# Cross-attention over two layers: keys and turned rows move to another PSUM bank, and small jobs change their piece

**Trace summary.** The page is one execution under the profiler, slowest core; times in us unless marked ns, Lnnn a source line. Parts: engine busy times, 40 slices in busy tenths (PEclk is TensorE's granted clock), DMA queues, the critical chain, the costliest instruction groups (busy, mean ns, idle before and its releaser), DMA issues.

```text
span 1939.7 us, 36380 instructions
## 1 busy us (share of the span) xinstructions
PE 1837.8 (95%) x11521; PEld 1140.2 (59%) x11521; DVE 1356.0 (70%) x1808; ACT 1029.8 (53%) x1762; POOL 570.8 (29%) x1164
## 2 busy tenths in 40 slices
PE   2899999999999999999999999999999999999995
PEld 1565565665665665665665665665665565566551
DVE  4567676776776776776776776777777777677673
ACT  1355555555555555555555555555555555555552
POOL 1222223323323323323323323323332332332321
PEclk7899999999999999999999999999999999999997
DMA  6334534334334334434333333333333333333321
GB/s 244 101 121 157 145 115 130 126 114 131 126 113 131 126 113 131 127 112 134 127 117 130 125 111 121 122 121 108 121 124 106 123 122 105 124 124 110 120 71 35
DMA packets 200892, 235.90 MB, mean 122 GB/s; under 512 B 41707, under 2 KB 176101, under 8 KB 199813
## 3 DMA queue, kind: packets, MB, share of 16 engines
q1 hardware_dynamic: 200836, 235.19, 37.7%
HBM read 101.39 MB, written 22.02 MB: 64 GB/s over the span
## 4 chain that ended last, share of the span: by engine, by line
PE 82%; ACT 6%; DVE 4%; SPq 3%; issue 3%; DMA 2%; POOL 0%; DVEq 0%; ACTq 0%; POOLq 0%
PE pv L750 16%; PE sc L720 13%; PE ms L737 13%; PE job L812 12%; PE job L792 11%; PE job L768 9%; PE job L779 8%; ACT probs L495 3%; DVE mx L608 3%; SPq L293 2%; DMA beta<-in_beta 1%; ACT oraw L503 1%; ACT kf L522 1%; DVE vs L615 1%; ACT yT L550 0%
## 5 line engine op out<-in xcount | busy, mean ns | idle before, releaser
L608 DVE TENSOR_REDUCE mx<-ms 112x2 f32<-112x750 f32 x1024 | 936.5, 936 | 536.3 <-PE ms L737 533.5
L495 ACT ACTIVATE probs<-sc 125x896 f32<-125x896 f32 x768 | 705.6, 919 | 512.8 <-PE sc L720 509.3
L737 PE MATMUL ms<-ks,qs 96*112 96x375 bf16 x2048 | 507.6, 329 | 45.4 <-DVE mx L608 26.8
L720 PE MATMUL sc<-qs,ks 99*125 99x448 bf16 x1536 | 428.4, 360 | 20.6 <-ACT probs L495 10.5
L737 PEld LDWEIGHTS ms<-ks,qs 96*112 96x112 bf16 x2048 | 249.1, 130 | 223.4 <-issue 64.5
L750 PE MATMUL pv<-probs,vs 125*32 125x448 f32 x3072 | 319.1, 549 | 0.0
L720 PEld LDWEIGHTS sc<-qs,ks 99*125 99x125 bf16 x1536 | 188.9, 137 | 199.4 <-ACT probs L495 94.3
L792 PE MATMUL job<-wo,on 128*112 128x512 f32 x512 | 254.0, 599 | 5.7 <-POOL on L437 5.7
L812 PE MATMUL job<-xT,wq 128*128 128x112 f32 x2048 | 255.2, 278 | 3.4 <-ACT kf L522 1.1
L812 PEld LDWEIGHTS job<-xT,wq 128*128 128x128 f32 x2048 | 242.3, 192 | 26.6 <-ACT kf L522 24.6
L623 DVE RECIPROCAL orec<-osum 128x112 f32<-128x112 f32 x256 | 215.2, 842 | 7.5 <-DMA osum<-oraw 7.5
(11 more groups left out here) (53 smaller groups left out, 1036.1 us busy)
## 6 DMA issues: line engine op xcount, KB each, us to landing
ctxT<-in_ctxT SPq DMA_DIRECT2D x64, 750.0 KB, 5.6
qs<-qp SPq DMA_DIRECT2D x768, 56.0 KB, 2.4
ks<-kp SPq DMA_DIRECT2D x768, 46.9 KB, 2.4
osum<-oraw SPq DMA_DIRECT2D x128, 112.0 KB, 2.6
oc<-oraw SPq DMA_DIRECT2D x128, 112.0 KB, 2.6
mask<-in_mask SPq DMA_DIRECT2D x64, 164.1 KB, 2.3
xT<-in_xT SPq DMA_DIRECT2D x32, 224.0 KB, 6.0
xin<-in_x SPq DMA_DIRECT2D x32, 224.0 KB, 5.9
```

Source lines behind the costliest of these rows:

```text
L495: nc.scalar.activation(probs[0:KCS, k, :, :], sc[0:KCS, :, 0:GL], ACT.Exp)\
L608: nc.vector.tensor_reduce(mx[o][:, 2 * j:2 * j + 2], ms[j % 2][0:S, :, 0:S2], AX_X, ALU.max)\
L720: last = nc.tensor.matmul(sc[0:KCS, j, 0:GL], ks[p][0:KM, g, rows], qs[p][0:KM, g, :], start=True, stop=not masked)
L737: last = nc.tensor.matmul(ms[j % 2][0:S, n, 0:S2], qs[o][0:KT, g, S * c:S * c + S], ks[o][0:KT, g, :], start=True, stop=True)
```

**Starting point.**

| what | before |
|---|---|
| profiled execution: time, span | 1941.57 us, 1939.7 us |
| TensorE busy with matmuls | 1837.8 us (95%) |
| VectorE, ScalarE, GpSimd busy | 1356.0, 1029.8, 570.8 us |
| mean granted TensorE clock | 0.982 (1.00 in the middle of the span) |
| TensorE's share of the chain that ended last | 82% |
| ScalarE's, VectorE's share of it | 6%, 4% |
| first piece of queries to first piece of queries of the next slot, layer 0 | 902.60 to 931.61 us |
| a maximum of piece 2 to that of the next slot, layer 1 (VectorE) | 1501.00 to 1529.58 us |

**Task.**

```python
q = hidden_state @ Wq + bq                       # 112 x 512
k = encoder_hidden_state @ Wk + bk               # 375 x 128
v = encoder_hidden_state @ Wv + bv               # 375 x 128
scores = jnp.einsum('bkgld,bksd->bkgls', q, k) * scale + mask
attn = jax.nn.softmax(scores, axis=-1)
out = jnp.einsum('bkgls,bksd->bkgld', attn, v) ... @ Wo + bo
x = out + hidden_state
y = (x - mu) * jax.lax.rsqrt(var + EPS) * gamma + beta
```

**Modification.** Keys and turned rows are computed in `pv` instead of `job`, with waits to match. Turned rows move from the end of piece 7 to piece 6, ahead of the queries; the turned maxima of the batch ahead move from piece 8 to piece 7 and are one matmul with 128 weight columns (80 of them zeros) instead of 48. The output projection is one head in each of the pieces 8 to 11 instead of 0, 1, 2, 1. The first part of the keys comes inside piece 3, before the turned maxima. VectorE's statistics move to piece 0, the centring and the result rows to piece 4, and one pair of maxima moves from piece 2 to piece 1 (pieces 1 to 2 had 1 and 2 pairs, and get 2 and 1).

```diff
-PAIRS_AT = [2, 1, 2, 2, 0, 1, 1, 1, 2, 2, 1, 1]
+PAIRS_AT = [2, 2, 1, 2, 0, 1, 1, 1, 2, 2, 1, 1]
...
-        mp = sb("mp", [S, PARTS, HH], BF16)
+        mwide = sb("mwide", [S, P], BF16)
+        mp = mwide[:, 0:PARTS * HH].rearrange("p (a b) -> p a b", a=PARTS)
...
-                        nc.scalar.activation(kf[:, :], job[:, 0:S2], ACT.Identity, bias=bk[lay[3]][:, 0:1])\
+                        nc.scalar.activation(kf[:, :], pv[:, 0:S2], ACT.Identity, bias=bk[lay[3]][:, 0:1])\
...
+                    if k == 6 and s_ok and lay[4] == 0:
+                        act.wait_ge(t_ps[p], stored + 1)
...
+                        nc.scalar.copy(yT[:, :, :].rearrange("p a b -> p (a b)"), pv[:, 0:GL])\
+                          .then_inc(yT_ready[p], 1)
...
-                    if k == 7 and s_ok and lay[4] == 0:
...
-                    if k == 8 and a_ok:
+                    if k == 7 and a_ok:
                         m_out(o, 0, ahead, (p, main + 1) if m_ok else None)
...
                             if k == 0 and step == 0 and s_ok:
                                 residual()
-                            if k == 1 and s_ok:
                                 statistics()
                                 deviation()
...
-                            if k == 2 and step == 1 and s_ok:
+                            if k == 4 and s_ok:
                                 centred()
-                            if k == 3 and step == 0 and s_ok:
                                 result_rows()
...
-                        if h == 0:
+                        if h == 1:
+                            pe.wait_ge(pv_evac[u][0], n + 1)
+                        else:
                             pe.wait_ge(v_ready[u], n + 1)
-                        if before is not None:
-                            need(pe, pv_evac[before[0]][1 - h], before[1])
+                            if s_ok and lay[4] == 0:
+                                pe.wait_ge(yT_ready[p], stored + 1)
+                            elif j_ok:
+                                pe.wait_ge(k_evac[p], proj + 1)
+                            elif p_ok:
+                                pe.wait_ge(pv_evac[o][1], post + 1)
...
-                        nc.tensor.matmul(job[0:PARTS * HH, 0:S], mp[:, :, :].rearrange("p a b -> p (a b)"), negident[:, :],
+                        nc.tensor.matmul(job[:, 0:S], mwide[:, :], negident[:, :],
...
+                        if k == 3 and j_ok:
+                            project_keys((0,))
                         if k == 3 and m_ok:
                             max_columns(p, 1, main)
...
+                        if k == 6 and s_ok and lay[4] == 0:
+                            transpose_rows()
                         if k == 6 and j_ok:
                             project_queries((2, 3))
                         if k == 7 and m_ok:
-                            values(p, 0, main, (o, post + 1) if p_ok else None)
-                        if k == 7 and s_ok and lay[4] == 0:
-                            transpose_rows()
-                        if k == 8 and a_ok:
+                            values(p, 0, main)
+                        if k == 7 and a_ok:
                             max_columns(o, 0, ahead)
-                        if k == 9 and p_ok:
-                            project_outputs((0,))
-                        if k == 10 and p_ok:
-                            project_outputs((1, 2))
-                        if k == 11 and p_ok:
-                            project_outputs((3,))
+                        if k >= 8 and p_ok:
+                            project_outputs((k - 8,))
                         next_maximum()
-                        if k == 3 and j_ok:
-                            project_keys((0,))
```

More of the change, by code:

```diff
@@ L400, in _ @@
             nc.gpsimd.memset(neghalf[:, :], -0.5).then_inc(ids, 1)
-            pool.wait_ge(ids, 5)
+            nc.gpsimd.memset(mwide[:, :], 0.0).then_inc(ids, 1)
+            pool.wait_ge(ids, 6)
             nc.gpsimd.affine_select(out=ident[:, :], in_=ident[:, :], compare_op=ALU.not_equal, fill=1.0,
@@ L530, in slot @@
                         nc.scalar.copy(kp[p][:, 1, :], kr[:, :]).then_inc(k_p2[p], 1)
+                    if k == 6 and s_ok and lay[4] == 0:
+                        act.wait_ge(t_ps[p], stored + 1)
+                        if not isinstance(stored, int) or 2 * stored + p > 0:
+                            need(act, yT_out[o], 16 * (stored + p))
+                        nc.scalar.copy(yT[:, :, :].rearrange("p a b -> p (a b)"), pv[:, 0:GL])\
+                          .then_inc(yT_ready[p], 1)
                     if k == 6 and j_ok:
@@ L582, in _ @@
             dve.wait_ge(flag_row, 1)
-            nc.vector.tensor_reduce(mrow[:, 0:1], pv[0:1, 0:P], AX_X, ALU.max).then_inc(flag_ok, 1)
+            nc.vector.tensor_reduce(mrow[:, 0:1], sc[0:1, 0, 0:P], AX_X, ALU.max).then_inc(flag_ok, 1)
             dve.wait_ge(flag_ok, 1)
@@ L739, in maximum, with values @@
                         last.then_inc(ms_ps[o], 1)
-                    def values(u, h, n, before):
-                        if h == 0:
+                    def values(u, h, n):
+                        if h == 1:
+                            pe.wait_ge(pv_evac[u][0], n + 1)
+                        else:
                             pe.wait_ge(v_ready[u], n + 1)
-                        if before is not None:
-                            need(pe, pv_evac[before[0]][1 - h], before[1])
+                            if s_ok and lay[4] == 0:
[4 more added lines that the diff above has]
+                                pe.wait_ge(pv_evac[o][1], post + 1)
                         for chunk in range(KC):
@@ L775, in project_keys @@
                         if 0 in chunks:
-                            take_job_bank()
+                            if p_ok:
+                                pe.wait_ge(pv_evac[o][1], post + 1)
                             pe.wait_ge(ctx_in[p], 16 * (proj + 1))
                         for t in chunks:
-                            last = nc.tensor.matmul(job[:, 0:S2], wk[lay[3]][:, t, :], ctxT[p][:, t, :],
+                            last = nc.tensor.matmul(pv[:, 0:S2], wk[lay[3]][:, t, :], ctxT[p][:, t, :],
                                                     start=(t == 0), stop=(t == DC - 1))
@@ L782, in project_keys @@
                             last.then_inc(k_ps[p], 1)
-                            job_free[0] = (k_evac[p], proj + 1)
                     def project_outputs(heads):
@@ L798, in transpose_rows @@
                     def transpose_rows():
-                        take_job_bank()
+                        if j_ok:
+                            pe.wait_ge(k_evac[p], proj + 1)
+                        elif p_ok:
+                            pe.wait_ge(pv_evac[o][1], post + 1)
                         pe.wait_ge(y_ready[p], stored + 1)
                         for t in range(DC):
-                            last = nc.tensor.transpose(job[:, S * t:S * t + S], y[p][:, P * t:P * t + P], ident[0:S, 0:S])
+                            last = nc.tensor.transpose(pv[:, S * t:S * t + S], y[p][:, P * t:P * t + P], ident[0:S, 0:S])
                         last.then_inc(t_ps[p], 1)
-                        job_free[0] = (yT_ready[p], stored + 1)
                     def project_queries(heads):
@@ L828, in slot @@
                         if k == 0 and p_ok:
-                            values(o, 1, post, (o, post + 1))
+                            values(o, 1, post)
                         if k == 1 and a_ok:
@@ L865, in _ @@
             pe.wait_ge(flag_col, BLOADS + 1)
-            nc.tensor.transpose(pv[0:1, 0:P], mcol[:, :], ident[:, :]).then_inc(flag_row, 1)
+            nc.tensor.transpose(sc[0:1, 0, 0:P], mcol[:, :], ident[:, :]).then_inc(flag_row, 1)
             pe.wait_ge(w_in[0], 16 * NW[0])
```

**Effect.** New time over old: 0.9587, so faster.

The kernel after takes 1860.7 us (median of 4 runs, 1858.5 to 1861.71) against 1939.64 us before, measured in the same rounds: a ratio of 0.9587, with a 95% interval of 0.9573 to 0.9601. That is 79 us less.

What follows compares the result with a forecast made beforehand. TensorE was taken to bound the kernel; gains of 0.9 us a slot per layer, less layer 0's loss, left 32 x 0.55 + 32 x 0.9 = 46 us, so 1892 us was predicted, range 1872 to 1918 us.

Steps and rivals of the forecast that it cites:

- That TensorE bounds the kernel and can only gain what it waits: Whole kernel: TensorE is 95% busy at full mid-kernel clock, so time falls only by its waits inside a slot.
- Piece 3: 0.32 and 0.41 us from VectorE's wait: Piece 3: a pair of maxima no longer waits for VectorE, gaining 0.32 us (layer 0) or 0.41 us (layer 1).
- the wider weight load: TensorE's order: the only new thing entering it, with no gain counted; matmul work removed was called next to nothing.
- The queries, which no longer wait for the keys' copy: Queries: with keys in their own bank they start without waiting for a copy, an estimated 0.1 us a slot.
- Piece 8, where the scores wait for the exponential behind the copy of the turned rows: Piece 8: copy leaves the path and an output head fills the exponential's wait, gaining 0.47 us (layer 0), about 0.4 (layer 1).
- The loss in layer 0: Layer 0: next slot's first maxima wait for the last stacked queries, giving back 0.3 to 0.4 us a slot.

**Why the prediction was wrong.**

The direction was right, the size was not: 1892 us was forecast, a gain of 46 us with 1872 us as the lowest time of the range, and 1860.7 us was measured, a gain of 79 us. The main cause of the gain is that several costs in piece 3, one behind the other, went together: the stretch up to the scores of piece 4 got 0.73 us shorter, of some 1.3 us in each of the 64 slots (a slot is one batch in one layer and has 12 pieces). Before, the second maxima waited there for VectorE's reduction, and behind that wait two others lay hidden, for VectorE's copy of the values and for ScalarE's copy of the turned maxima, both in the shared bank `job`. VectorE's new order alone took nothing off (1941.3 for 1940.6 us). The keys in a bank of their own alone took 19 us off, nearly all of it at the queries (0.29 us a slot, against 0.03 us up to piece 4). Both together took 36 us off, so 17 us came of piece 3 only when both waits were gone. The wider operand is worth a further 18 us (with the 48 columns put back in the kernel after it took 1878.6 us), and nothing where those waits stand (1941.3 for 1940.6 us). The rest is the keys' place ahead of the turned maxima, which hides the values' copy (0.15 to 0.16 us a slot), and the moves in pieces 6 to 11 (0.3 us a slot); both are read from traces, and neither was tried alone.

- **That TensorE bounds the kernel and can only gain what it waits.** Right for most of the gain: as many matmuls, its share of the chain 82% before and 90% after, and the granted clock 0.982 and 0.980. But the 18 us of the wider operand came out of TensorE's own row, where the forecast had next to nothing.
- **Piece 3: 0.32 and 0.41 us from VectorE's wait, and the wider weight load worth next to nothing.** This is the step that failed most. The stretch up to piece 4 gained 0.73 us in both layers. The idle time put down to VectorE was the largest of several waits (0.48 us a slot from start to start, in both layers; the 0.32 us was one slot's row). Removing it alone gained nothing: the turned maxima then waited for VectorE's copy of the values, and the keys for ScalarE's copy of the turned maxima, which comes after an exponential. And the operand was not free: a 48-column matmul between 112- and 128-column ones cost 0.24 us more than a 128-column one where nothing covered it. In the kernel before a wait stood behind it and hid that, so no row showed it as idle. The Trainium skill, in TensorEngine Tiling (Array Packing), Key Properties, says that changing the tiling mode drains the engine. The 0.09 us more ahead of the turned maxima fit such a drain; that a 48-column operand changes the mode was not tested here.
- **The queries, which no longer wait for the keys' copy: 0.1 us, an estimate.** Mis-sized: 0.29 to 0.30 us. The start came 0.19 us earlier, and the group itself got 0.10 us shorter: its first weight load now starts 0.16 us ahead of the group's matmuls (with the keys' bank changed alone, too), and started together with them before.
- **Piece 8, where the scores wait for the exponential behind the copy of the turned rows: 0.47 and 0.4 us.** The mechanism was right and the size too high: the stretch from piece 6 on gained 0.34 and 0.27 us. The 0.47 us was the idle time of the weight loads; the matmuls lost only some 0.28 us there (0.64 us from start to start, where 0.36 us is usual). The output head covers the exponential but brought its own wait, for the copy of the turned maxima out of `job`, and lasts 0.95 us for 0.86 us.
- **The loss in layer 0, 0.3 to 0.4 us, as the last stacked queries land late.** It didn't come: in the kernel after the maxima started as the last queries landed in 5 of 62 slots. The slot that it was read from was an exception. There the six issues of keys ahead of them in the queue took 4.92 us, as one of them took 1.70 us and not 0.59 us; in most slots they took 3.75 to 3.8 us, and in the steady slots of layer 0 the last queries landed 1.4 to 1.5 us before the maxima, not 0.3 us. In a slot of the kernel after with the long kind (4.90 us) the wait does come. Its timeline:

```profile
880.18 0.18 PEld L737 LDWEIGHTS ms<-ks,qs 96*112 96x112 bf16 x2 [0.52 <-DMA qs<-qp]
```

  This term alone was 11 us of the 33 us that the forecast fell short; piece 3 was some 23 us, the queries 12 us, and piece 8 took back 8 us (each is the difference a slot times the slots that it was taken for, which gives 38 us on steady slots).

**What to carry to other kernels.**

An idle time names only the wait that ends last. Before it is taken off a sum as a gain, look for what would be waited for next: here waits for VectorE's copy and for ScalarE's copy stood behind the one for VectorE's reduction, and with that one gone they took back its 0.48 us (0.16 us, 0.24 us, and 0.07 us in a longer group). The same holds the other way round: a cost that stands ahead of a wait (the narrow operand) shows as nothing until the wait is gone, so a change tried alone and found worthless may be worth 18 us behind another. Read a wait from start to start, against a place where nothing waits: the idle time in a row showed 0.41 us where 0.48 us was lost, and that of the weight loads 0.47 us where 0.28 us was. And a term that rests on one slot of a loop should be read in several slots first.

**What the runs showed of the hardware.**

- One matmul with 48 weight columns between wider ones cost TensorE 0.29 us from start to start (0.41 us for 0.32 us from the maxima's start ahead of it, 0.16 us in it, 0.36 us for 0.32 us behind it); with 128 columns, 80 of them zeros, it took 0.05 us and nothing around it, so the width saved 0.24 us. The weighted values, whose operand has 32 columns, start 0.41 us after the maxima ahead of them too. The weight load of the turned maxima took 0.10 us in either width, while the 112-column load of the maxima took 0.13 us. The Trainium skill, in TensorE: Matmul & The Clock Gate, on the weight-path modes, says that the fast weight load is on for 128 columns of a type other than FP32. That 128 columns loaded faster than 112 agrees with it.
- A group of f32 matmuls that starts after a wait is itself longer by about 0.1 us: the queries 1.87 us for 1.77 us, the keys 0.73 us for 0.63 us, the output head 0.95 us for 0.86 us. So a wait costs more than the idle time that the profile shows before it.
